# First loads, splits, transposes and the place of the contraction in a fused lookup and interaction kernel

## The diff under test

- Index list, row numbers, field numbers and the mask come in one load (misc). The identity, the pick matrices and the selections come in one load of 16-bit values, widened on ScalarE. The small tables come in two loads instead of five, and the first two lookups wait for the first of them alone. The filler memset between the gathers is half as long.
- The small fields and the gathered rows are split into high part and remainder before they are transposed: ScalarE writes the high part, VectorE subtracts. One product then puts both parts in place.
- A pick is, for each of 5 sets, a product of the high part and one of the remainder, both fp32r, in place of one fp32 product. Its result is copied to x_parts once, by ScalarE.
- The small fields' four transposed banks are copied two by ScalarE, two by VectorE.
- The pick of phase 0 stands behind the transposes, and the spare products are spread otherwise.
- contract_d(p - 1) stands behind layer1(p, 0) instead of behind arrange(p, 2).

```diff
-WARM = (6, 8, 4)
-SPACE = 320
+WARM = (6, 6, 6, 5)
+SPACE = 160
...
-            for f, n, nh, c in banks:
-                c1 = c + n * nh * D
-                sp.dma_start(small[:, c:c1], small_in[:, c:c1]).then_inc(s_small_in, 16)
-            sp.dma_start(pick_set[:, :, :], pick_in).then_inc(s_pick, 16)
-            sp.dma_start(sel_raw[:, :, :], sel_in).then_inc(s_sel_in, 16)
+            for i, c, c1 in ((0, 0, HALF_COL), (1, HALF_COL, SCOLS)):
+                sp.dma_start(small[:, c:c1], small_in[:, c:c1]).then_inc(s_small_in[i], 16)
+            sp.dma_start(sels_raw[:, :], sels_in).then_inc(s_sel_in, 16)
...
+            dve.wait_ge(s_eshi, 1)
+            dve.tensor_tensor(es_parts[:, 1:, 32:64], es[:, :, :], es_parts[:, 1:, 0:32].bitcast(F32), ALU.subtract).then_inc(s_eslo, 1)
+
+            def split_low(p):
+                j0, jn = plan[p][2:]
+                dve.wait_ge(s_ghi, p + 1)
+                dve.tensor_tensor(xg_low[:, j0:j0 + jn, :], xg[:, j0:j0 + jn, :], xg_high[:, j0:j0 + jn, :].bitcast(F32),
+                                  ALU.subtract).then_inc(s_glo, 1)
+
+            split_low(0)
...
-            x_low(0)
-            for k in range(4):
-                small_low(k)
+            for k in (1, 3):
+                dve.wait_ge(s_str, k + 1)
+                dve.tensor_copy(*small_x(k)).then_inc(s_sxv, 1)
             dve.wait_ge(s_ones, 2)
             for p in range(NPH):
-                if p >= 1:
-                    x_low(p)
                 for n in range(3):
                     multiply(p, n)
                 spread_x(p)
-                for n in range(3, NPROD):
-                    multiply(p, n)
+                multiply(p, 3)
+                multiply(p, 4)
+                if p + 1 < NPH:
+                    split_low(p + 1)
+                multiply(p, 5)
+                multiply(p, 6)
...
-            act.activation(sel[:, :, :], sel_raw[:, :, :], ACT.Copy).then_inc(s_sel, 1)
...
+            raw, c = sels_raw[:, :].bitcast(BF16), P + PICKS
+            act.activation(sels[:, 0:c], raw[:, 0:c], ACT.Copy).then_inc(s_idn, 1)
+            act.activation(sels[:, c:], raw[:, c:], ACT.Copy).then_inc(s_sel, 1)
+
+            def split_high(p):
+                j0, jn = plan[p][2:]
+                act.wait_ge(s_gather[p], 16 * jn)
+                act.activation(xg_high[:, j0:j0 + jn, :], xg[:, j0:j0 + jn, :], ACT.Copy).then_inc(s_ghi, 1)
+
+            def copy_x(p):
                 act.wait_ge(s_pk, p + 1)
-                act.activation(x_parts[0:64, x_cols(p)], b_x[0:64, picked(p)], ACT.Copy).then_inc(s_xhi, 1)
...
+                act.activation(x_parts[0:64, x_cols(p)], b_x[0:64, picked(p)], ACT.Copy).then_inc(s_x, 1)
...
+            split_high(0)
+            act.wait_ge(s_es, NSB)
+            act.activation(es_parts[:, 1:, 0:32], es[:, :, :], ACT.Copy).then_inc(s_eshi, 1)
+            for k in (0, 2):
+                act.wait_ge(s_str, k + 1)
+                act.activation(*small_x(k), ACT.Copy).then_inc(s_sxa, 1)
             for p in range(NPH):
-                x_high(p)
-                if p == 0:
-                    for k in range(4):
-                        small_high(k)
+                copy_x(p)
...
                 for k in range(4):
                     for d in range(DQ):
-                        for r in (SMALL_HIGH, SMALL_LOW):
-                            m = pe.matmul(b_str[k][r:r + 32, d * NB:(d + 1) * NB], es[:, k * DQ + d, :], ident, start=True, stop=True)
+
+                        two = es_parts[:, k * DQ + d:k * DQ + d + 2, :].rearrange("b d c -> b (d c)")
+                        m = pe.matmul(b_str[k][:, d * NB:(d + 1) * NB], two, ident, start=True, stop=True)
                     m.then_inc(s_str, 1)
...
-                    m = pe.matmul(view[:, js[0] - first:js[-1] + 1 - first, s, :], pick_set[:, s, :], xg[:, js[0]:js[-1] + 1, :],
-                                  start=True, stop=True)
...
+                    pe.matmul(to, pick_set[:, s, 32:96], xg_high[:, js[0]:js[-1] + 1, :], start=True, stop=False)
+                    m = pe.matmul(to, pick_set[:, s, 0:64], xg_low[:, js[0]:js[-1] + 1, :], start=False, stop=True)
                 m.then_inc(s_pk, 1)
...
             look_up_small()
-            pick(0)
             spare(WARM[2], b_l1[1])
             transpose_small()
+            pick(0)
+            spare(WARM[3], b_arr[1])
             pe.wait_ge(s_sel, 1)
-            pe.wait_ge(s_slo, 4)
+            pe.wait_ge(s_sxa, 2)
+            pe.wait_ge(s_sxv, 2)
...
                 arrange(p, 2)
-                if p >= 1:
-                    contract_d(p - 1)
                 arrange(p, 3)
                 if p == 0:
                     pe.wait_ge(s_w0r, 1)
                 layer1(p, 0)
+                if p >= 1:
+                    contract_d(p - 1)
                 layer1(p, 1)
```

More of the change, by code:

```diff
@@ L11 @@
 I32 = mybir.dt.int32
+U16 = mybir.dt.uint16
 ALU = mybir.AluOpType
@@ L80, in small_banks, with build @@
     return out, col
-def build(nc, idx_in, idf_in, table, small_in, pick_in, sel_in, w0_in, w1_in, wt_in, wdense_in, consts_in, out, highs, NF, D, M1, M2, ND):
+def build(nc, misc_in, idf_in, table, small_in, sels_in, w0_in, w1_in, wt_in, wdense_in, out, highs, NF, D, M1, M2, ND):
     H = P
@@ L102, in build @@
     NSB = len(banks)
+    HALF_COL = banks[2][3]
     BC = 4
@@ L119, in sem, with part @@
             return ctx.enter_context(nc.semaphore(name))
-        idx_raw = sb("idx_raw", [P, GATHERS + 1 + SMALL], I32)
-        ids_b = idx_raw[:, GATHERS + 1:GATHERS + 1 + SMALL]
+        misc = sb("misc", [P, GATHERS + 1 + SMALL + 1 + SMALL + HALF_B], I32)
+        at = [0]
+        def part(n):
+            at[0] += n
+            return misc[:, at[0] - n:at[0]]
+        idx_raw, first_row, ids_b = part(GATHERS), part(1), part(SMALL)
+        row_no, number, mask = part(1).bitcast(F32), part(SMALL).bitcast(F32), part(HALF_B).bitcast(F32)
         ids_f = sb("ids_f", [SMALL, NB], I32)
@@ L134, in build @@
         es = sb("es", [P, D, 32])
+        es_parts = sb("es_parts", [P, 1 + D, 64], F32R)
         xg = sb("xg", [KG, GATHERS, D])
-        pick_set = sb("pick_set", [KG, SETS, 64])
-        sel_raw = sb("sel_raw", [P, ARRS, KR])
-        sel = sb("sel", [P, ARRS, KR], F32R)
+        xg_high = sb("xg_high", [KG, GATHERS, D], F32R)
+        xg_low = sb("xg_low", [KG, GATHERS, D], F32R)
+        PICKS = SETS * 96
+        sels_raw = sb("sels_raw", [P, P + PICKS + ARRS * KR], U16)
+        sels = sb("sels", [P, P + PICKS + ARRS * KR], F32R)
+        ident = sels[:, 0:P]
+        pick_set = sels[0:KG, P:P + PICKS].rearrange("k (s f) -> k s f", f=96)
+        sel = sels[:, P + PICKS:P + PICKS + ARRS * KR].rearrange("k (i r) -> k i r", r=KR)
         w0_raw = sb("w0_raw", [KR, 2, NPROD * H])
@@ L149, in build @@
         dense_t = dense[:, M1:M1 + NB]
[L150 to L154, removed]
         x_parts = sb("x_parts", [P, NB * D], F32R)
@@ L184, in build @@
         s_idx = sem("idx_ready")
-        s_small_in = sem("small_tables_loaded")
-        s_pick = sem("pick_loaded")
+        s_small_in = [sem(f"small_tables_loaded{i}") for i in range(2)]
         s_sel_in = sem("selections_loaded")
@@ L190, in build @@
         s_wt = sem("mlp_weights_loaded")
-        s_consts = sem("consts_loaded")
         s_gather = [sem(f"gathered{p}") for p in range(NPH)]
@@ L202, in build @@
         s_str = sem("small_fields_transposed")
-        s_shi = sem("small_high_ready")
-        s_slo = sem("small_low_ready")
+        s_eshi = sem("small_fields_high_ready")
+        s_eslo = sem("small_fields_low_ready")
+        s_sxa = sem("small_x_copied_by_scalar")
+        s_sxv = sem("small_x_copied_by_vector")
+        s_idn = sem("identity_and_pick_ready")
         s_sel = sem("selections_ready")
@@ L207, in build @@
         s_ones = sem("xd_ones_ready")
+        s_ghi = sem("gathered_high_ready")
+        s_glo = sem("gathered_low_ready")
         s_pk = sem("x_picked")
-        s_xhi = sem("x_high_ready")
-        s_xlo = sem("x_low_ready")
+        s_x = sem("x_ready")
         s_arr = sem("arrangement_made")
@@ L248, in g_out, with small_x @@
             return dst, b_g[s][:, 0:G * HALF_N].rearrange("q (g c f) -> q g c f", c=HALF_B, f=XF)
[L250 to L254, removed]
+        def small_x(k):
+            return (x_parts[SMALL_HIGH:P, :].rearrange("r (b d) -> r d b", d=D)[:, k * DQ:(k + 1) * DQ, :],
+                    b_str[k][SMALL_HIGH:P, :].rearrange("r (d b) -> r d b", d=DQ))
         @block.sync
         def _(sp):
-            sp.dma_start(idx_raw[:, :], idx_in).then_inc(s_ids, 16)
-            sp.dma_start(consts[:, :], consts_in).then_inc(s_consts, 16)
-            for f, n, nh, c in banks:
-                c1 = c + n * nh * D
-                sp.dma_start(small[:, c:c1], small_in[:, c:c1]).then_inc(s_small_in, 16)
-            sp.dma_start(pick_set[:, :, :], pick_in).then_inc(s_pick, 16)
```

(64 more changed lines are left out.)

## The computation

```python
e = jnp.stack([tbl_0[ids[:, 0]], ..., tbl_38[ids[:, 38]]], axis=1)   # batch, 39, 16
x0 = h = e
for W in (W0, W1):                                                   # 128 outputs each
    Wr = W[:, :, 0].reshape(Hout, x0.shape[1], Hk)
    h = jnp.einsum('bfd,bqd,hfq->bhd', x0, h, Wr)
    outs.append(h)
z = jnp.sum(jnp.concatenate(outs, axis=1), axis=2)
h = jnp.concatenate([z, dense_ctx], axis=1)
h = jnp.maximum(h @ W_top1 + b_top1, 0.0)
h = jnp.maximum(h @ W_top2 + b_top2, 0.0)
y = h @ W_top3
```

## Baseline

| what | before |
|---|---|
| time, median of 3 runs | 96.66 us (96.41 to 97.66) |
| the profiled execution's own time | 97.16 us |
| its span, slowest of 8 cores | 94.9 us (others 90.3 to 94.1 us) |
| TensorE products busy | 80.1 us, 84% |
| TensorE weight loads busy | 69.1 us, 73% |
| VectorE busy | 39.9 us, 42% |
| ScalarE busy | 30.1 us, 32% |
| GpSimd busy | 42.8 us, 45% |
| chain that ended last | TensorE 71%, DMA 10%, GpSimd 7%, issue 7% |
| granted TensorE clock of the core, mean | 0.946 |

### One profiled run, no edit

How to read it: one execution, slowest core, us unless ns; L and a number is a source line. 1 busy time by engine, 2 the same in 40 slices (tenths; PEclk the granted TensorE clock), 3 DMA queues, 4 the chain that set the end, 5 groups by cost and what they waited for, 6 DMA issues and landing times.

```text
span 94.9 us, 1637 instructions; the slowest of 8 cores (90.3 to 94.9 us)
## 1 busy us (share of the span) xinstructions
PE 80.1 (84%) x640; PEld 69.1 (73%) x640; DVE 39.9 (42%) x84; ACT 30.1 (32%) x55; POOL 42.8 (45%) x57
## 2 busy tenths in 40 slices
PE   4699790299728999799989998998999789999992
PEld 1173680249627999699979996997999668999980
DVE  1274199160877712449247543944482151000010
ACT  4100002023925002482367128525812571000231
POOL 3689989988988998998990000000000000000000
PEclk9999999956997558999999999999999999999999
DMA  1799984172441461069710000000000000000000
GB/s 16 154 241 149 214 167 96 27 233 34 110 174 8 64 220 8 4 166 311 266 24 4 0 7 0 0 0 0 0 7 0 3 0 0 0 7 0 0 0 0
DMA packets 3019, 6.44 MB, mean 68 GB/s; under 512 B 1072, under 2 KB 2110, under 8 KB 2884
## 3 DMA queue, kind: packets, MB, share of 16 engines
q1 hardware_dynamic: 2152, 6.09, 24.6%
q0 software_dynamic: 832, 0.24, 3.6%
q10 hardware_dynamic: 28, 0.01, 0.0%
HBM read 6.31 MB, written 0.00 MB: 66 GB/s over the span
## 4 chain that ended last, share of the span: by engine, by line
PE 71%; DMA 10%; POOL 7%; issue 7%; ACT 1%; DVE 1%; DVEq 0%
PE b_l L535 31%; PE b_l L565 9%; DMA xg<-in_table,idx 8%; PE b_g L548 6%; PE b_arr L520 6%; PE b_x L511 6%; POOL xg L285 5%; PE b_l L484 2%; DMA idx_raw<-in_idx 2%; PE b_g L484 2%; PE b_l L456 2%; PE b_g L575 2%; POOL spacer L287 2%; PE b_x L526 1%; PE b_arr L484 1%
## 5 line engine op out<-in xcount | busy, mean ns | idle before, releaser
L285 POOL DMA_INDIRECT xg<-in_table,idx x26 | 32.2, 1237 | 6.4 <-issue 4.5
L535 PE MATMUL b_l<-w,prod 117*128 117x128 f32 (+1 forms) x224 | 32.5, 297 | 0.3 <-DVE prod L360 0.3
L535 PEld LDWEIGHTS b_l<-w,prod 117*128 117x128 f32 (+1 forms) x224 | 29.9, 207 | 1.1 <-issue 0.5
L360 DVE TENSOR_TENSOR prod<-arr,b_arr 117x384 f32<-117x384 f32 (+3 forms) x42 | 19.6, 504 | 16.5 <-PE b_arr L520 9.4
L520 PE MATMUL b_arr<-x_parts,sel 128*117 128x384 f32 (+1 forms) x30 | 10.8, 395 | 2.5 <-issue 2.5
L426 ACT ACTIVATE g_sb<-b_g 128x480 f32<-128x480 f32 (+1 forms) x11 | 9.7, 976 | 3.2 <-PE b_g L548 3.2
L414 ACT ACTIVATE arr<-b_arr 117x384 f32<-117x384 f32 (+1 forms) x18 | 7.8, 454 | 8.7 <-PE b_arr L520 8.1
L287 POOL MEMSET spacer<- 128x320 f32 x26 | 9.9, 382 | 0.1
L511 PE MATMUL b_x<-xg,pick 125*64 125x80 f32 (+3 forms) x60 | 5.6, 245 | 4.3 <-DMA xg<-in_table,idx 4.3
L565 PE MATMUL b_l<-g_sb,w 128*128 128x128 f32 x78 | 9.0, 277 | 0.0
L565 PEld LDWEIGHTS b_l<-g_sb,w 128*128 128x128 f32 x78 | 8.8, 192 | 0.1
(11 more groups left out here) (71 smaller groups left out, 66.1 us busy)
## 6 DMA issues: line engine op xcount, KB each, us to landing
w<-in_w SPq DMA_DIRECT2D x3, 640.0 KB, 4.5
wt<-in_wt SPq DMA_DIRECT2D x1, 1026.0 KB
w_raw<-in_w SPq DMA_DIRECT2D x1, 819.0 KB
w<-in_w SPq DMA_DIRECT2D x1, 576.0 KB, 3.8
small<-in_small SPq DMA_DIRECT2D x2, 240.0 KB, 3.9
xg<-in_table,idx POOLq DMA_INDIRECT x26, 3.8
small<-in_small SPq DMA_DIRECT2D x2, 192.0 KB, 5.9
sel_raw<-in_sel SPq DMA_DIRECT2D x1, 292.5 KB, 10.7
```

Source lines behind the costliest of these rows:

```text
L285: pool.indirect_dma_start(xg[:, j, :], None, table, bass.IndirectOffsetOnAxis(ap=idx[0:KG, j:j + 1], axis=0)).then_inc(s_gather[p], 16)
L360: dve.tensor_tensor(prod[0:K, at % PROD_RING, 0:N], arr[p % 2][i][0:K, 0:N], b_arr[(ARRS * p + j) % BANKS][0:K, 0:N], ALU.mult).then_inc(s ...
L535: m = pe.matmul(b_l1[p % 2][:, g * H:(g + 1) * H], prod[0:K, at % PROD_RING, g * P:(g + 1) * P], w0[0:K, n * H:(n + 1) * H], start=(n == 0 ...
```

## Measured

Faster: a run takes 11.3% less time than it did.

The time fell from 96.61 us (median of 4 runs, 96.41 to 97.66) to 85.55 us (median of 4, 85.21 to 85.94), by 11.06 us. The ratio is 0.8875, with a 95% interval of 0.8825 to 0.8926.

What follows compares the result with a forecast made beforehand. The prediction took the start and then TensorE to bound the kernel: 96.66 us less 4.5 (start), 1.5 (phase 0 clock) and 2.2 (contraction wait), with nothing for picks, gives 88.5 us, range 85.5 to 92.5.

Steps and rivals of the forecast that it cites:

- Start of phase 0: Before phase 0: earlier gather, splits, 16 transposes and copies done near 23.3 us instead of 27.96, about 4.5 us saved.
- smaller first loads: At the start: smaller first loads should bring the first gather in at about 17.5 us instead of 18.30.
- Phase 0: Layer-1 records in phase 0: if spare products keep the clock up, half the slow ones go; up to 3 us, counted 1.5.
- Contraction: Wait before the contraction in five phases: VectorE has the next product begun before TensorE needs it; 0.45 us each, 2.2 us.
- Picks: Ten pick records per phase: ten 80-column products need 0.8 to 1.6 us against 0.81; nothing gained, perhaps lost.
- The way to end slower: Gather queues behind larger load packets until 23 us, phase 0 starts later, picks double: about 99.5 us; slower by over 2%: 0.03.

## Review

### Why the prediction was right on the whole, and 3 us too careful

The kernel became 11.06 us faster; 8.2 us were forecast (88.5 us). The direction and the places were right; the time, 85.55 us, lies at the lower edge of the forecast range (85.5 to 92.5). Along core 6 before and core 7 after, by the timelines, up to the copy of the result by ScalarE (11.72 us in all; the two profiled executions differ by 11.69):

| part | forecast | before | after | gain |
|---|---|---|---|---|
| start of phase 0 | 4.5 us | 27.96 us | 23.49 us | 4.5 us |
| phase 0, to the second pick | 1.5 us | 7.42 us | 4.92 us | 2.5 us |
| second pick to the end | 2.2 us | 57.97 us | 53.22 us | 4.75 us |

**The main cause** is thus no single step, but a phase 0 that starts 4.5 us earlier and is 2.5 us shorter, and five later phases that are shorter by some 0.9 us each (7.74 us for 8.62). Fewer first loads bring the first gather in 2.75 us earlier (15.55 for 18.30 us) and the sums of the small fields 1.3 us earlier (15.40 for 16.66); with the loads cut up again, which delays both, the kernel took 87.81 us, 2.3 us more. TensorE has the full clock in phase 0, which the spare products before it bring: without them it took 86.95 us, 1.4 us more. TensorE no longer waits ahead of the contraction: with the contraction alone put back in its old place it took 88.25 us, 2.7 us more, the largest part that one run shows. Shorter picks and the one-pass transposes do the rest; they were read from the traces and not undone one by one, so their shares are not shown by a run.

**Start of phase 0: the sum was right by luck, its terms were not.** The forecast put phase 0 at 23.3 us; it came at 23.49. But the gather was put at 17.5 us, "smaller first loads", by their bytes, and it landed at 15.55. A single further load of 228 KB, about the bytes saved, left it at 15.77 us; cutting the loads up as before put it at 18.4. Number and issue of the loads count more than their bytes. The Trainium skill, "DMA: Bandwidth & Descriptors", section "Why small descriptors are slow (HBM only)", names a fixed overhead for each packet; the two runs agree in direction (1,689 packets at 137 GB/s with the loads cut up, 1,102 at 161 GB/s with the further load, for the same 2.53 MB), but neither shows that this overhead is the reason. What was won there was given back behind it: the forecast did not see that the clock would fall to 0.50 after the 3.1 us wait ahead of the transposes. The 16 transposes and the first pick were to take 2.6 us (19.2 to 21.8) and took 4.7 (17.23 to 21.89), 3.64 of them in the transposes, and the five spares took 2.16 us. The gather came 2 us too early for the forecast and the transposes and the pick 2 us too long: the two errors cancelled.

**Phase 0: right mechanism, too small.** The forecast said that phase 0 would lose half of its slow records, "up to 3 us", if the spare products kept the clock up, and counted 1.5. They did not keep it up: it had fallen before them. They brought it back to 1.00 some 0.5 us into the phase, and the rest of it ran at that: 2.5 us here, and the 0.55 us by which phase 1 of the kernel before was still slow (9.17 against 8.62 us). The Trainium skill, "TensorE: Matmul & The Clock Gate", section "HAM oscillation — how this bites in real kernels", has TensorE fall back to the lower clock when it idles in waits; the traces agree on all eight cores of the changed kernel, with 0.50 granted after waits of 2.81 to 3.36 us, while with longer filler memsets between the gathers one core waited 2.81 us and kept 1.00.

**Contraction: right.** 0.45 us in each of five phases, 2.2 us, were forecast because VectorE has the next product ready before TensorE comes to it. Put back alone, the contraction costs 2.70 us in the time and 0.52 us a phase in the trace. The wait itself is 0.45 us as forecast; some 0.07 us a phase more go to the contraction's own stretch of the chain (1.09 us in the old place, 1.02 in the new).

**Picks: the step that failed.** The forecast gave the split picks no gain: "ten of 80 columns need 0.8 to 1.6 us against 0.81", drawn from three 40-column products at 0.08 us each. The ten took 0.57 us: products half as wide were no lower bound (they load 128 columns of weights, a pick 64; whether that is the reason was not tested). That is 0.24 us a phase, some 1.2 us in five. The layer-1 products right behind the pick became shorter by another 0.12 us a phase (1.41 us for 1.53); the cause of that stays open.

**The way to end slower did not come.** The forecast had the gather's packets queue behind larger load packets until 23 us. The gather landed at the latest at 15.7 us on any core, earlier than on any core before (15.88 to 18.30 where the chain shows it).

### What to carry to other kernels

Where one engine does all the work, look in its chain for waits of half a microsecond that recur in each phase, and put independent work of the next phase in front of them: a wait of 0.45 us in each of five phases was worth 2.7 us. Price the first loads by how many there are and when the last is issued, not by their bytes alone. Ahead of a stretch bound by TensorE, see which granted clock it will start with; spare products that took 2.16 us were worth keeping, for without them phase 0 began only 0.9 us sooner and the kernel was 1.4 us slower.

### What the runs showed of the hardware that was not expected

- The length of the wait ahead of the transposes does not tell alone which clock they get, and the clock can make up for a late start. On core 4 of the changed kernel TensorE waited 2.81 us, and the transposes had 0.50; with the filler memsets as long as before, core 7 waited 2.81 us as well, and the clock stayed at 1.00. What decides between the two was not found. The first four transposes of either core in TensorE's timeline, and the windows of the latter core:

```profile
16.50 1.09 PE L503 MATMUL b_l<-sels,es_parts 128*128 128x128 f32 x4 [2.81 <-DVE es_parts L343]
...
15.90 0.63 PE L503 MATMUL b_l<-sels,es_parts 128*128 128x128 f32 x4 [2.81 <-DVE es_parts L343]
...
14.00:16.00 2.00, 0.10 (x1) 0.14 (x2) 1.30 (x4) 0.83 (x2) 1.77 (x3) 1.00 0.59 101
16.00:18.00 2.00, 2.00 (x22) 2.00 (x22) 1.97 (x4) 1.44 (x2) 1.82 (x3) 1.00 0.60 206
18.00:21.00 3.00, 2.71 (x20) 1.72 (x19) 1.72 (x4) 1.57 (x4) 2.81 (x4) 1.00 0.08 9
```

- The 16 transposes took 1.97 us there, against 3.64 at 0.50. With the first loads cut up again, core 6 had its gather only at 17.60 us, but waited 1.95 us ahead of the transposes and had 1.00 from there to the end; it ended at 81.39 us, no later than the cores of the changed kernel (80.08 to 81.63).
- One fp32r pass with both parts side by side, in place of two fp32 products, halves the transposes, no more: 16 took 1.97 us at the full clock, where the 32 of the kernel before took 3.68 to 3.69 us on five cores.
